# Layer 1's first projections laid into layer 0's last two slots of a four-layer graph network

## The edit

- PE computes layer 1's projections 0 and 1 in slot 14 and 2 and 3 in slot 15, and from there on stays two graphs ahead of its aggregations. The last two pieces of layer 0's v projection move from slot 14 to slot 13. In slot 15 the output product of graph 14 lies between the two turns.
- The node feeds of pairs 0 to 4 are made in slots 12 to 14 (before: pairs 0 to 2); pairs 0 to 3 are turned into layer 0's spent inputs `xt`. Pairs 5 to 10 are made at layer 1's slots 0, 2, 4, 10, 12, 14.
- The split of layer 2's `wb` moves from DVE's slots 12 and 13 of layer 0 to layer 1's slots 3, 5, 7 and 9, in four parts; the sums of degrees come up to one slot pair earlier.
- PSUM banks of layers 1, 2 and 3 are dealt out anew.

```diff
@@ pieces_beside
-    if g == G - 2:
-        return (last, V0), (last, V1), None
-    if g == G - 1:
+    if g == G - 3:
+        return (m, V1), (last, V0), (last, V1)
+    if g >= G - 2:
         return None, None, None
...
-DEGREES_BESIDE = {1: (0,), 3: (1, 2), 5: (3,), 7: (4,), 9: (5,), 11: (6,), 13: (7,)}
+DEGREES_BESIDE = {1: (0,), 3: (1, 2), 5: (3, 4), 7: (5,), 9: (6,), 11: (7,)}
@@ Layer0.tensor
         self.turn(pe, g, 0)
         if pieces[0]:
             self.project(pe, *pieces[0])
+        if g == G - 1:
+            self.output(pe, g - 1)
         self.turn(pe, g, 1)
         if g + 1 < G:
             self.score(pe, g + 1)
-        if g >= 1:
-            self.output(pe, g - 1)
+            if g >= 1:
+                self.output(pe, g - 1)
         beside(0)
         if pieces[1]:
             self.project(pe, *pieces[1])
+        if g == G - 2:
+            self.after.project(pe, 0)
         self.context(pe, g)
         if pieces[2]:
             self.project(pe, *pieces[2])
+        if g == G - 2:
+            self.after.project(pe, 1)
         beside(1)
@@ Feed
-    EARLY = {12: 0, 13: 1, 14: 2}
+    FIRST = 4
+    EARLY = {12: (0, 1), 13: (2, 3), 14: (4,)}
+    BESIDE = {0: 5, 2: 6, 4: 7, 10: 8, 12: 9, 14: 10}
...
+        self.turned_first = [layer0.xt[:, k].rearrange("p k n -> p (k n)").bitcast(F16).rearrange("p (c n) -> p c n", n=N) for k in range(self.FIRST)]
@@ Layer1
-        self.ps_proj, self.ps_agg = [sh.banks[5], sh.banks[0]], [sh.banks[1], sh.banks[2]]
+        self.ps_proj, self.ps_agg = sh.banks[4:6], sh.banks[0:2]
...
+    def aggregate(self, pe, g):
+
+        pe.wait_ge(self.proj_sb, g + 1)
+        if g == 0:
+            pe.wait_ge(self.sh.adj_t_loaded, 16)
+        if g < 2:
+            pe.wait_ge(self.layer0.attn, 2 * G - 1 + g)
+        wait(pe, self.z_done, g - 1)
+        self.nc.tensor.matmul(self.ps_agg[g % 2][:, 0:D], self.sh.adj_t[:, g, :], self.xw[g % 3][:, 0, :],
+                              start=True, stop=True).then_inc(self.agg_done, 1)
     def tensor(self, pe, g):
+        if g == 0:
+            self.aggregate(pe, g)
+        if there(g + 2):
+            self.project(pe, g + 2)
+        if there(g) and g > 0:
+            self.aggregate(pe, g)
@@ Layer1.vector
-        if there(g) and g % 2 == 0:
-            self.feed.copy_lo(dve, n // 2 + 1)
+        if g in Feed.BESIDE:
+            self.feed.rest(dve, Feed.BESIDE[g])
...
+        if g in Layer2.SPLITS:
+            self.after.split_b(dve, chain, Layer2.SPLITS[g])
@@ Layer2
+    SPLITS = {3: 0, 5: 1, 7: 2, 9: 3}
...
-        self.ps_a, self.ps_b, self.ps_s = [sh.banks[3], sh.banks[6]], [sh.banks[5], sh.banks[0]], [sh.banks[4], sh.banks[7]]
-        self.ps_ay, self.ps_az = sh.banks[1], sh.banks[2]
+        self.ps_a, self.ps_b, self.ps_s = sh.banks[2:4], sh.banks[6:8], sh.banks[4:6]
+        self.ps_ay, self.ps_az = sh.banks[0:2]
...
+    def split_b(self, dve, chain, part):
+
+        nc, w = self.nc, self.wb
+        half, kt = divmod(part, KT)
+        if part == 0:
+            w.invert(nc, chain)
+        if half == 0:
+            chain.mark(nc.vector.tensor_scalar(w.hi[:, kt], w.raw[:, kt], w.inverse[:, 0:1], None, ALU.mult))
+            return
...
+        last = nc.vector.scalar_tensor_tensor(out=w.lo[:, kt], in0=w.raw[:, kt], scalar=w.inverse[:, 0:1], in1=w.hi[:, kt], op0=ALU.mult, op1=ALU.subtract)
```

More of the change, by code:

```diff
@@ L106, in magnitudes, with invert, high @@
         return last
-    def high(self, nc, chain):
+    def invert(self, nc, chain):
         chain.link(nc.vector.tensor_scalar(self.scale[:], self.scale[:], HEADROOM, TINY, ALU.mult, ALU.max))
         chain.link(nc.vector.reciprocal(self.inverse[:], self.scale[:]))
+    def high(self, nc, chain):
+        self.invert(nc, chain)
         for i, (a, b) in enumerate(self.groups):
@@ L483, in scalar @@
             self.copy_piece(act, *pieces[1])
+        if g == G - 2:
+            self.after.copy(act, 0)
         self.copy_ctx(act, g)
@@ L486, in scalar @@
             self.copy_piece(act, *pieces[2])
+        if g == G - 2:
+            self.after.copy(act, 1)
         beside(1)
@@ L489, in scalar @@
             self.exp_of_adj(act, m + 1)
-        if g in Feed.EARLY:
-            self.feed.round(act, Feed.EARLY[g])
+        for pair in Feed.EARLY.get(g, ()):
+            self.feed.round(act, pair)
     def magnitude_x(self, dve, m):
@@ L679, in vector @@
             self.degrees(dve, chain, pair)
-        if g in Feed.EARLY:
-            self.feed.rest(dve, Feed.EARLY[g])
+        for pair in Feed.EARLY.get(g, ()):
+            self.feed.rest(dve, pair)
     def project(self, pe, m, c):
@@ L910, in transpose, with block @@
         pass
+    def block(self, k):
+        return self.turned_first[k] if k < self.FIRST else self.turned[k % self.BUFFERS]
     def copy_hi(self, act, k):
@@ L935, in turn @@
         sp.wait_ge(self.lo_done, k + 1)
-        if k < self.BUFFERS:
+        if k < self.FIRST:
+            sp.wait_ge(self.layer0.xt_lo_done, k + 1)
+        elif k < self.FIRST + self.BUFFERS:
             sp.wait_ge(self.layer0.proj_done, 1 + PIECE_ORDER.index((PAIRS_OF_GRAPHS - 1, KB)))
@@ L940, in turn @@
             sp.wait_ge(self.projected[layer], 2 * pair + 2)
-        sp.dma_start_transpose(self.turned[k % self.BUFFERS], self.halves[k % 2][:].rearrange("p i h d -> p (i h d)")).then_inc(self.fed[k % 2], 16)
+        sp.dma_start_transpose(self.block(k), self.halves[k % 2][:].rearrange("p i h d -> p (i h d)")).then_inc(self.fed[k % 2], 16)
     def graph(self, pe, n):
@@ L947, in graph @@
             pe.wait_ge(self.fed[k % 2], 16 * (k // 2 + 1))
-        return [[self.turned[k % self.BUFFERS][:, 4 * i + KT * half + kt, :] for kt in range(KT)] for half in range(2)]
+        return [[self.block(k)[:, 4 * i + KT * half + kt, :] for kt in range(KT)] for half in range(2)]
 class Weights:
@@ L990, in __init__ @@
         feed.projected.append(self.proj_done)
+        layer0.after = self
     def sync(self, sp):
@@ L1017, in scalar, with copy @@
         nc, n = self.nc, self.FIRST + g
-        if there(g) and g % 2 == 0:
[L1019 to L1027, removed]
+        if g in Feed.BESIDE:
+            self.feed.round(act, Feed.BESIDE[g])
+        if there(g + 2):
+            self.copy(act, g + 2)
         if there(g - 5):
             self.norm.result(act, n - 5)
+    def copy(self, act, g):
+        act.wait_ge(self.proj_done, g + 1)
+        if g == 0:
+            act.wait_ge(self.w_ready, 1)
+        wait(act, self.z_done, g - 2)
+        self.nc.scalar.mul(self.xw[g % 3][:], self.ps_proj[g % 2][:].rearrange("p (h d) -> p h d", h=2),
+                           self.w.scale[:]).then_inc(self.proj_sb, 1)
     def vector(self, dve, chain, g):
         nc, n, old, older = self.nc, self.FIRST + g, g - 1, g - 2
-        if there(g) and g % 2 == 0:
-            self.feed.copy_lo(dve, n // 2 + 1)
+        if g in Feed.BESIDE:
+            self.feed.rest(dve, Feed.BESIDE[g])
         if there(old):
@@ L1051, in vector, with project @@
             self.norm.variance(n - 2)
-    def tensor(self, pe, g):
[L1054 to L1080, removed]
+        if g in Layer2.SPLITS:
+            self.after.split_b(dve, chain, Layer2.SPLITS[g])
+    def project(self, pe, g):
+        if g == 0:
+            pe.wait_ge(self.w_ready, 1)
+            pe.wait_ge(self.layer0.proj_sb, len(PIECE_ORDER))
+        halves = self.feed.graph(pe, self.FIRST + g)
+        wait(pe, self.proj_sb, g - 1)
+        split_product(self.nc, self.ps_proj[g % 2][:], halves, self.w.slabs()).then_inc(self.proj_done, 1)
+    def aggregate(self, pe, g):
+        pe.wait_ge(self.proj_sb, g + 1)
+        if g == 0:
+            pe.wait_ge(self.sh.adj_t_loaded, 16)
[4 more added lines that the diff above has]
+                              start=True, stop=True).then_inc(self.agg_done, 1)
+    def tensor(self, pe, g):
+        if g == 0:
+            self.aggregate(pe, g)
+        if there(g + 2):
+            self.project(pe, g + 2)
+        if there(g) and g > 0:
+            self.aggregate(pe, g)
 class Layer2:
@@ L1119, in __init__ @@
         feed.projected.append(self.b_done)
+        before.after = self
     def sync(self, sp):
@@ L1173, in split_b_high @@
     def split_b_high(self, dve, chain):
-        self.wb.high(self.nc, chain)
+        pass
     def split_b_low(self, dve, chain):
-        self.wb.low(self.nc, chain)
-        self.nc.vector.memset(self.row[:], 0.0).then_inc(self.w_ready, 1)
+        pass
+    def split_b(self, dve, chain, part):
[6 more added lines that the diff above has]
+            return
+        if kt == 0:
+            chain.settle(chain.n)
+        last = nc.vector.scalar_tensor_tensor(out=w.lo[:, kt], in0=w.raw[:, kt], scalar=w.inverse[:, 0:1], in1=w.hi[:, kt], op0=ALU.mult, op1=ALU.subtract)
+        if kt == 0:
+            chain.mark(last)
+        else:
+            last.then_inc(self.w_ready, 1)
     def gpsimd(self, pool, g):
```

(9 more changed lines are left out.)

## The program it belongs to

```python
x = _layernorm(x + L0(x, nodemask, adj, adj, W_qkv, W_out, b_out))   # 8-head attention + adj + exp(-adj)
x = _layernorm(x + L1(x, adj, W))
x = _layernorm(x + L2(x, adj, Wv, bv, aw, ab, Wk, bk))
x = _layernorm(x + L3(x, adj, W, a))

def L1(x, adj, W):
    deg = jnp.sum(adj, axis=-1, keepdims=True)
    agg = jnp.einsum('bij,bjf->bif', adj, x) / jnp.maximum(deg, EPS)
    cat = jnp.concatenate([x, agg], axis=2)
    return jax.nn.relu(jnp.einsum('bnf,of->bno', cat, W))

def L2(X, A, Wv, bv, aw, ab, Wk, bk):
    Xw = X @ Wv + bv
    sj, si = Xw @ aw[:d, 0], Xw @ aw[d:, 0]
    e = leaky_relu(sj[:, None, :] + si[:, :, None] + ab[0], 0.2)
    alpha = A * jnp.exp(e)
    transition = alpha / (jnp.sum(alpha, axis=-1, keepdims=True) + 1e-12)
    H = 0
    for k in range(3):
        H = H + Xk @ Wk[k] + bk[k]
        Xk = jnp.einsum('bij,bjd->bid', transition, Xk)
    return jax.nn.relu(H)
```

## Where the time went without the edit

| what | value |
|---|---|
| time, median of 3 (range) | 294.39 us (293.31 to 294.84) |
| the profiled execution's own time | 293.94 us |
| its span, slowest core (core 0) | 292.1 us, mean granted clock 0.978 |
| spans of cores 1 to 7 | 291.2, 289.7, 290.5, 289.2, 288.8, 288.9, 288.9 us |
| mean granted clock, cores 3 to 7 | 0.989, 0.989, 0.988, 0.988, 0.989 |
| PE busy over the span | 90% |
| DVE busy | 81% |
| ACT busy | 72% |
| POOL busy | 49% |
| chain that ended last, by engine | PE 57%, DVE 18%, DMA 6%, ACT 5% |

### One profiled run, no edit

One profiled execution on the slowest core, in us unless ns is written; L12 is line 12 of the kernel. 1 busy time (PEld: TensorE's weight loads), 2 busy tenths in 40 slices (PEclk: granted clock), 3 DMA queues, 4 the chain that ended last, 5 costly groups with the idle time before them and its releaser, 6 DMA issues.

```text
span 292.1 us, 6297 instructions; the slowest of 8 cores (288.8 to 292.1 us)
## 1 busy us (share of the span) xinstructions
PE 263.1 (90%) x1924; PEld 192.7 (66%) x1924; DVE 236.4 (81%) x713; ACT 209.3 (72%) x617; POOL 144.6 (49%) x279
## 2 busy tenths in 40 slices
PE   7796999999999999999978899999999999667860
PEld 6674787777877778777755565556666667445640
DVE  4876879699797987888888658886998997989883
ACT  2685868668677686667775446889878886687863
POOL 2041143552636515254187565557466556176874
PEclk9998999999999999999999799999999999999995
DMA  6899788000000000000041403462231121312413
GB/s 177 205 260 305 179 164 311 6 3 1 3 0 2 0 2 3 1 2 0 0 40 36 71 5 72 83 80 54 50 62 36 37 45 38 67 38 47 132 68 116
DMA packets 31170, 20.47 MB, mean 70 GB/s; under 512 B 26144, under 2 KB 27296, under 8 KB 30752
## 3 DMA queue, kind: packets, MB, share of 16 engines
q1 hardware_dynamic: 31136, 20.06, 29.3%
HBM read 11.67 MB, written 2.10 MB: 47 GB/s over the span
## 4 chain that ended last, share of the span: by engine, by line
PE 57%; DVE 18%; DMA 6%; issue 5%; ACT 5%; POOL 3%; POOLq 3%; SPq 2%; DVEq 0%; ACTq 0%
PE bank L88 30%; PE bank L759 7%; DMA a_xt<-in_xt 6%; DVE a_prob L561 5%; PE bank L745 4%; PE bank L721 3%; PE bank L732 3%; ACT bank L426 3%; PE bank L1079 2%; PE bank L1284 2%; PE bank L1290 2%; POOL n_y L1409 2%; POOLq L861 1%; DVE a_negmax L549 1%; DVE a_weight L557 1%
## 5 line engine op out<-in xcount | busy, mean ns | idle before, releaser
L426 ACT ACTIVATE bank<-bank,a_negmax 128x128 f32<-128x128 f32 x128 | 44.1, 352 | 22.8 <-DVE a_negmax L549 22.8
L561 DVE SCALAR_TENSOR_TENSOR a_prob<-bank,a_weight,a_gate 128x128 f32<-128x128 f32 x128 | 36.0, 344 | 1.1
L88 PE MATMUL bank<-a_xt_hi,a_w_hi 128*128 128x256 f16 x128 | 35.2, 275 | 0.0
L88 PE MATMUL bank<-a_xt_lo,a_w_hi 128*128 128x256 f16 x128 | 35.0, 273 | 0.0
L88 PE MATMUL bank<-a_xt_hi,a_w_lo 128*128 128x256 f16 x128 | 34.9, 273 | 0.0
L336 POOL TENSOR_TENSOR a_gate<-a_exp_adj,s_adj 128x256 f32<-128x256 f32 x8 | 5.8, 728 | 56.1 <-ACT a_exp_adj L419 56.1
L759 PE MATMUL bank<-a_w_out,a_ctx_t 128*128 128x256 f32 x128 | 32.4, 398 | 0.0
L426 ACT ACTIVATION_READ_ACCUMULATOR bank<-bank,a_negmax 128x1 f32 x128 | 27.8, 217 | 0.0
L759 PEld LDWEIGHTS bank<-a_w_out,a_ctx_t 128*128 128x128 f32 x128 | 24.4, 200 | 3.5
L549 DVE TENSOR_REDUCE a_negmax<-bank 128x4 f32<-128x512 f32 x32 | 20.6, 684 | 5.8 <-PE bank L721 5.7
L869 ACT ACTIVATE s_x<-n_y,n_shift,n_rstd 128x256 f32<-128x256 f32 x41 | 24.0, 591 | 1.4 <-POOL n_shift L863 1.4
(11 more groups left out here) (199 smaller groups left out, 775.6 us busy)
## 6 DMA issues: line engine op xcount, KB each, us to landing
a_xt<-in_xt SPq DMA_DIRECT2D x8, 256.0 KB, 16.4
s_x<-in_x SPq DMA_DIRECT2D x2, 1024.0 KB, 16.7
result<-s_x SPq DMA_DIRECT2D x7, 256.0 KB, 2.0
a_w_raw<-in_w_qkv SPq DMA_DIRECT2D x3, 512.0 KB, 6.1
s_adj_t<-in_adj_t SPq DMA_DIRECT2D x1, 1024.0 KB, 19.3
s_adj<-in_adj SPq DMA_DIRECT2D x1, 896.0 KB, 14.3
a_w_out<-in_w_out SPq DMA_DIRECT2D x1, 512.0 KB, 16.2
b_w_in<-in_w SPq DMA_DIRECT2D x1, 512.0 KB, 13.7
```

What stands on the lines that cost most here:

```text
L88: last = nc.tensor.matmul(dst, left[a][kt], right[b][kt], start=i == 0, stop=i == len(passes) - 1)
L426: last = nc.scalar.activation(block, block, ACT.Exp, bias=self.negmax[s][:, c:c + 1], accum_out=self.rowsum[s][:, c:c + 1])
L561: last = nc.vector.scalar_tensor_tensor(out=self.prob[s][:, c, :], in0=self.ps_score[s][:, c * N:(c + 1) * N], scalar=self.weight[s][:, c: ...
```

## Expected

PE's gaps bound layer 0's end, DVE layer 1's: up to 5.5 us (core 0) or 3.8 us gained, 1.5 to 2 us back, 3 us taken: 294.4 - 3 = 291.4 us, 288.6 to 294.8 us in 8 of 10 cases.

## Measured

Slower: a run takes 0.68% more time than it did.

The changed kernel took 295.62 us (median of 18 runs, 294.67 to 298.0) beside 294.86 us for the kernel before on the same chips. The ratio is 1.0068, 95% interval 1.0042 to 1.0094. The two medians alone lie 0.3% apart.

A forecast was written before the change was run, and what follows sets the result against it.

The forecast's parts named there:

- the gaps at the end of layer 0 would be filled: End of layer 0: moved v pieces and layer 1 projections fill PE's gaps; up to about 3.8 us idle goes.
- leaving layer 2's split out of DVE's last slots helps there: End of layer 0: the 1.27 us weight split, ahead of slot 15's maxima, leaves DVE's loop; no separate gain given.
- 1.5 to 2 us would be given back because DVE becomes the bound of layer 1 by its load: Near layer 1's end: PE only aggregates and waits for DVE, whose work becomes the bound; 1.5 to 2 us lost.
- layers 2 and 3 would carry the gain through unchanged: Layers 2 and 3, work and order unchanged, carry through 3.5 us on core 0, 2 us on the others.
- the low clock of core 0 (0.60 and 0.72 for 5 us), of which the other cores were said to have less or none, would go: Behind layer 0's gaps: core 0's low clock perhaps goes too, saving 1.7 us there.
- The strongest way to the other side: Layer 1: late DVE holds back aggregations, ACT waits, low clock follows; 296.5 us; slower by over 0.5% had 0.14.

## Review

### Why the prediction was wrong

**The main cause.** The kernel became slower because running two graphs ahead tied ACT and DVE into a ring in layer 1. ACT's copy of projection g + 2 into three buffers waits for z of graph g - 1 (z is what DVE makes of a graph's aggregation and its projection); DVE makes that z in the same slot, behind the low half of a feed, the float16 split of a pair of graphs that layer 2 needs later; and the low half waits for ACT's high half, which stands behind the copies before it. The round took 4.09 us for two graphs. From the end of layer 0 to layer 2's first product the changed kernel took 25.6 us, against 21.5 us of PE work (12 projections of 1.29 us and 14 aggregations of 0.43 us). With the low half moved behind z, and nothing else, this fell to 21.9 us, and the kernel went from 1.0068 to 0.9891 times the time before. The same edit in the kernel before changed nothing (1.0012).

**That the gaps at the end of layer 0 would be filled** (predicted: up to 3.8 us): right, with 3.0 us. PE's idle time there went from 1.5, 1.5 and 0.85 us before turns of slots 14 and 15 to 0.5 us before a turn of slot 13 and 0.4 us before an output product: from 3.9 to 0.9 us. The gain shows as work done: layer 0 ended at the same time (169.7 us, median of the cores) with 2 x 1.29 + 0.43 = 3.0 us more of PE's work done.

**That leaving layer 2's split out of DVE's last slots helps there**: right. With that split alone put back into DVE's slots 12 and 13 of layer 0, PE was idle for 0.85 and 1.2 us in slots 14 and 15, where the changed kernel had 0.4 us, and layer 0 ended 1.5 us later.

**That 1.5 to 2 us would be given back because DVE becomes the bound of layer 1 by its load**: this is the step that failed, in its mechanism and in its size. It added up DVE's busy time (0.87 of 27 us, and the split's parts, some 23.9 us) and compared it with PE's 24 us. That sum was too large, because the stage counted from layer 0's end is 24.0 us long before the change and not 27: DVE was busy for 21.9 us in it after the change. More than that, DVE's busy time did not set the end. From 170 to 180 us DVE was full (4.86 and 5.00 of 5 us) and PE did not wait; from 180 to 195 us, where PE came to wait, DVE was busy 3.71 to 3.87 of 5 us, less than the 4.36 us of the middle of layer 1 before the change, and it waited 5.9 us for ACT's high halves. With the split put back into layer 0, DVE had 2.6 us less to do, and the time from layer 0's end to layer 2's first product stayed at 25.1 to 25.6 us. With the low half moved behind z DVE had nearly all of its work, 21.0 us, and that time was 21.9 us. Some 4.1 us were given back, not 1.5 to 2, and the order of DVE's two steps accounts for 3.7 of them. The prediction had looked at how busy each engine was, and not at which z each copy waits for: `copy(g)` waits for `z_done` of g - 2, that is for the z of graph g - 3, in both kernels, a wait without effect when the copy of graph g stands in slot g, and a wait for the same slot's z when it stands in slot g - 2.

**That layers 2 and 3 would carry the gain through unchanged**: missed by about 1.4 us. From layer 2's first product to the end took 95.8 us before and 96.7 us after, although in the kernel before the last aggregation (0.43 us) still lay in that stretch (0.95 us, unrounded, and 0.43 us make the 1.4). The three terms, 3.0 us gained, 4.1 and 1.4 us lost, give the 2.5 us by which the median span grew (measured 2.6). After the change the first 12 products of layer 2 took 2.8 to 3.9 us, on all eight cores, where they take 1.96 us at the full clock. The low clock is most of the loss: with the split put back, three cores had the same gap of 2.30 us but kept the clock at 1.00, and they took 95.5 to 95.9 us for this stretch, the five others 96.6 to 97.8 us. A second cause appears where the ring is open. With the low half last the first 12 products took 1.96 us and the stretch was still 96.6 us. There layer 2 starts about 3 us earlier than before the change, and PE waits 0.2 to 0.7 us for POOL before some of its first aggregations. That this wait is the whole of it is not shown.

**That the low clock of core 0 (0.60 and 0.72 for 5 us), of which the other cores were said to have less or none, would go**: it moved. Behind the filled gaps of layer 0 the clock was 1.00 on every core from 165 to 190 us; around PE's new gap it was 0.90 and then 0.76 on core 3 (190 to 195 and 195 to 200 us), and every one of the eight cores had 0.66 to 0.81 in the lower of the two windows of 5 us between 190 and 200 us. Before the change, core 1 had lost as much at the end of layer 0 as core 0 (0.66 from 160 to 165 us, 0.34 x 5 = 1.7 us), and the six other cores had 1.00 there behind the same gaps. TensorE has levels of 1.2 and 2.4 GHz, and a value between 0.50 and 1.00 is a mix of them in the window. The Trainium skill (TensorE: Matmul & The Clock Gate, "What's actually happening") says that activity of the array releases the throttle and idle time brings it back; the trace of the changed kernel agrees, with 2.13 of 5 us busy where core 3's clock fell. But three cores of the kernel with the split put back kept 1.00 behind the same gap.

**The strongest way to the other side** had been named as DVE falling behind with the parts of the split, ACT waiting at the feed of pair 7 for layer 0's last normalisation, and low clock in the gaps, with 296.5 us. The time came near it (295.6 us), and low clock there was, but by another wait than the one named, so the nearness is partly luck. PE was busy 5.00 of 5 us beside the split's parts and the feed of pair 7; what held the aggregations were the low halves of the feeds of pairs 8, 9 and 10 ahead of z.

The Trainium skill (Perfetto Trace Analysis, "Optimization Strategy") says of a gap that repeats on the engine that should be saturated that it can mean too few buffers. Here that rule finds one link of the ring. Five buffers for ACT's copies brought 25.6 us down to 23.85 us; the order of two steps on DVE brought it down to 21.9 us, with three buffers.

### What to carry to other kernels

When an engine is made to run n steps further ahead, write down for each buffer which step's consumer a producer now waits for, and whether that consumer stands in the same slot: a wait that was two slots old becomes a wait for now, and it can close a ring with a second one that nobody moved. In a slot, do first what others wait for (here z) and last what is needed much later (here a feed's low half). An engine that is 75% busy can still set the pace (DVE at the end of layer 1 of the changed kernel), and one that is 96% busy need not (DVE with the low half last, 21.0 of 21.9 us), so before a stage is called bound by load, look at what its waits name.

### What was not expected of the hardware

The same gap can be followed by the low clock or not. In the changed kernel PE waited 0.45 us and then 2.30 us before layer 1's last aggregations, and every core had the low clock behind it; with the split put back the gaps were the same, and five cores had it and three kept 1.00. With five buffers the gaps were 0.29 and 1.66 us on all eight cores, and three of them had the low clock. It cost those three about 1.6 us (97.2 to 97.3 us against 95.5 to 95.8 us for the same last stretch). So two cores of one run, with the same program and the same gap, can differ by nearly as much as this whole change moved the time (0.7%, 2.0 us), and a stage is better compared by its stretch on all cores than by the slowest core's end.
